# Attention: P·V product issued as two 256-query pieces, reciprocal scaling on GpSimd, sums copied one step later

## The chip, the cores and the metric

One NeuronCore of one Trainium2 chip runs the whole program. The metric is the device time of one execution in microseconds, as the median of several runs. TensorE (PE, with its weight loads shown as PEld), VectorE (DVE), ScalarE (ACT), GpSimd (POOL) and the DMA queues (SP) work in parallel, each in its own program order, and wait for each other by semaphores.

## The reference, cut to what matters

Input x is (4, 1024, 128) in fp32; there are 16 heads of 8 columns. The kernel computes attention with a distance bias, a layer norm, a mixture-of-experts layer (64 experts, top 8, plus a shared one) and a second layer norm:

```python
scores = einsum('bhqd,bhkd->bhqk', q, k) / sqrt(8)
probs  = softmax(scores - slopes[h] * |q_pos - k_pos|, axis=-1)
out    = einsum('bhqk,bhkd->bhqd', probs, v)        # the product that the change touches
x = layernorm(x + out @ W_out.T + b_out)
x = layernorm(x + ffn(x))
```

All of the change lies in the attention stage.

## The kernel before, in words

Attention is done for 16 groups of 4 heads of one batch. A group has 16 steps (256 steps in all): query half `qh` (512 queries) times key tile `kt` (128 keys). I call 8 steps of one query half a *half*, and number a step by p % 8, so that steps 0 to 7 belong to one half.

In one step TensorE does, in program order (lines 653 to 677):

- `tile_first(t0)`, `scores(p, 1)`, `tile_second(t0)`, `scores(p, 3)`. `scores` writes keys by queries for one head into one of three PSUM banks of `ring_c` (`b_bank`); the two kinds of matmul use different row halves of the array and run in pairs. A "tile" is one of 512 extra score tiles (queries by keys, 1024 wide) from which DVE takes row maxima; it is computed 24 tiles ahead.
- `p_t_v(p - 2)`, the product of probabilities and values of two steps ago: for each of 4 heads one fp32 matmul with 32 weight columns and 512 queries, into the four 32-partition strips of the bank `accum_u`. The hardware runs each as two passes, so 8 matmul rows in the trace. It accumulates over the 8 steps of a half. The values carry a column of ones, so the sums of probabilities come out beside the output.
- `transpose_u` (step 2 only): four transposes of the previous half's sums.
- `tile_first(t0+1)`, `scores(p, 0)`, `tile_second(t0+1)`, `scores(p, 2)`.
- `transpose_max` at the start of step 5: one small transpose of the next half's maxima.

I call the four scores matmuls of a step O0, O1, O2, O3 in the order in which they are issued (heads 1, 3, 0, 2), and their exponentials by the same names. O0 and O1 stand before the product, O2 and O3 behind it.

ACT takes the exponentials in the same order (`exp`, line 865), each freeing its bank. A scores matmul needs the bank of the third entry before it (`b_bank`, line 584); the list `b_list` gives the order of entries, and the transposes are entries too. ACT also copies the finished sums out of `accum_u` (`take_u`, line 849) in step 1, between the exponentials of O2 and O3; `p_t_v` of the next half, in step 2, waits for that copy (line 624). After `transpose_u`, ACT copies the transposed rows (`take_u_rows`, line 856) in step 2, between O1 and O2.

DVE does two tiles per step (`pass_a_tile`, line 1009), and in step 3 the reciprocal of the sums (`u_recip`, line 1035) after its first tile and the scaling (`u_scale`, line 1040) after its second. POOL multiplies the diagonal blocks by a correction (line 1291; steps 0 to 3 of the first half of a group and 4 to 7 of the second), splits the maxima in step 4 (`split_max`), and stages the values (`stage_v`). From step 245 on, where the tiles are over, the output projection (`at_or_pr`) runs beside the last steps; its entry at(6), in step 253, waits for `attn_done`.

The order is written out by hand; there is no planner.

Of the kernel before, what the change touches and what calls it, by code (L numbers as in the profile page):

```python
# [26 lines left out]
B, S, D, H, HD = 4, 1024, 128, 16, 8  # L27
# [3 lines left out]
HG = 4  # L31
NG = B * H // HG
NQT = S // 128
# [6 lines left out]
STEPS = 2 * NQT  # L40
HALVES = 2 * NG
LAG = 2
# [52 lines left out]
def build(nc, a, out):  # L95
# [4 lines left out]
    with ctx:  # L100
# [6 lines left out]
        def sem(name):  # L107
            return ctx.enter_context(nc.semaphore(name))
# [112 lines left out]
        parts_out = [sem("q_parts_out"), sem("k_parts_out")]  # L221
        v_full = sem("v_full")
        v_taken = sem("v_taken")
        q_bias_in = sem("q_bias_in")
        stacked = [sem(f"stacked{n}") for n in range(3)]
        corr_ld = [sem(f"corr_ld{r}") for r in range(2)]
        a_full = sem("a_full")
# [68 lines left out]
        def b_step(p):  # L296

            e = []
            if p % NQT == 5 and p // NQT + 1 < HALVES:
                e.append(("max", p // NQT + 1))  # L300
            e += [("unit", STEPS * (p // STEPS) * HG + p % STEPS * HG + h) for h in ORDER[:2]]
            if p % NQT == 2 and p >= NQT:
                e.append(("u", p // NQT - 1))
            return e + [("unit", STEPS * (p // STEPS) * HG + p % STEPS * HG + h) for h in ORDER[2:]]

        b_list = [("max", 0)] + [x for p in range(N_STEP) for x in b_step(p)] + [("u", HALVES - 1)]
        b_at = {x: n for n, x in enumerate(b_list)}
# [1 line left out]
        def last_unit(p):  # L309

            return b_at[("unit", p * HG + ORDER[-1])]
# [21 lines left out]
        def tile_of(k):  # L333

            u, r = divmod(k, GROUP_TILES // 2)
            return 4 * u + r % 8 // 2, 2 * (r // 8) + r % 2

        def paired(cols, out):

            return cols.rearrange("p (g e j) -> p g e j" if out else "p (g j e) -> p g e j", g=H // HG, e=2)  # L340

        def diag_index(s):

            qh, kt = divmod(s, NQT)
            return None if kt // 4 != qh else (s if qh == 0 else s - 8)
# [5 lines left out]
        def _(sp):  # L351
# [14 lines left out]
            def load_q_bias(buf):  # L366

                for e in range(2):
                    sp.dma_start(q_stack[64 * e:64 * e + ROWS_BIAS, buf, :, :].rearrange("p a s -> p (a s)").bitcast(f32),
                                 q_bias[:, :]).then_inc(q_bias_in, 16)  # L370

            def load_bias(g):

# [125 lines left out]
        def _(pe):  # L499
# [46 lines left out]
            def tile_first(t):  # L546

                g, k = divmod(t, GROUP_TILES)
                if k == 0:
                    pe.wait_ge(stacked[g % 3], 16 * LOADS * (g // 3 + 1))  # L550
                    pe.wait_ge(q_bias_in, 32 * min(g + 1, 3))
                if t >= 2:
                    pe.wait_ge(a_free, t - 1)
                tile_half(t, 0)
# [55 lines left out]
            def transpose_u(n):  # L610

                psum = b_bank(b_at[("u", n)])
                pe.wait_ge(u_taken, n + 1)
                for t in range(4):
                    last = nc.tensor.transpose(psum[:, 128 * t:128 * t + 128],
                                               u_sb[:, n % 2, 128 * t:128 * t + 128], ident32[:, :])
                last.then_inc(b_full, 1)

            def p_t_v(p):

                i, s = divmod(p, STEPS)
                qh, kt = divmod(s, NQT)
                if kt == 0 and p >= NQT:
                    pe.wait_ge(u_taken, p // NQT)
                if s in (0, 4):
                    pe.wait_ge(v_staged, 2 * i + s // 4 + 1)
                if diag_index(s) is not None:
                    pe.wait_ge(diag_done, 8 * i + diag_index(s) + 1)
                else:
                    pe.wait_ge(b_free, last_unit(p) + 1)  # L630
                for h in range(HG):
                    last = nc.tensor.matmul(accum_u[32 * h:32 * h + 32, :], v_stage[:, kt, h, :],  # L632
                                            probs[:, s % NP_SLOTS, h, :], start=kt == 0, stop=kt == NQT - 1)
                last.then_inc(pv_done, 1)


            pe.wait_ge(qk_taken, 2)
# [15 lines left out]
            for p in range(N_STEP):  # L653
                t0 = 2 * p + LEAD
                tiles = t0 < TILES
                if p % NQT == 5 and p // NQT + 1 < HALVES:
                    transpose_max(p // NQT + 1)
                if p % NQT == 0:
                    pe.wait_ge(max_in, 32 * (p // NQT + 1))
                if tiles:  # L660
                    tile_first(t0)
                scores(p, ORDER[0])
                if tiles:
                    tile_second(t0)
                scores(p, ORDER[1])
                if p >= LAG:
                    p_t_v(p - LAG)
                if p % NQT == 2 and p >= NQT:
                    transpose_u(p // NQT - 1)
                if tiles:  # L670
                    tile_first(t0 + 1)
                scores(p, ORDER[2])
                if tiles:
                    tile_second(t0 + 1)
                scores(p, ORDER[3])
                for kind, c in a_step(p):
                    at_or_pr(kind, c)
            for p in range(N_STEP - LAG, N_STEP):
                p_t_v(p)
            transpose_u(HALVES - 1)  # L680
            pe.wait_ge(b_free, len(b_list))

# [123 lines left out]
        def _(act):  # L806
# [58 lines left out]
            def exp(p, h):  # L865

                entry = b_at[("unit", p * HG + h)]
                act.wait_ge(b_full, entry + 1)
                nc.scalar.activation(probs[:, p % NP_SLOTS, h, :], ring_c[:, entry % 3, :], ACT.Exp).then_inc(b_free, 1)  # L869
# [7 lines left out]
            for p in range(N_STEP):  # L877
                if p % NQT == 5 and p // NQT + 1 < HALVES:
                    take_max(p // NQT + 1)
                if p >= NP_SLOTS:  # L880
                    act.wait_ge(pv_done, p - NP_SLOTS + 1)
                exp(p, ORDER[0])
                exp(p, ORDER[1])
                if p % NQT == 2 and p >= NQT:
                    take_u_rows(p // NQT - 1)
                exp(p, ORDER[2])
                if p % NQT == 1 and p >= NQT:
                    take_u(p // NQT - 1)
                exp(p, ORDER[3])

            def std_dev(n, tiles):
                act.wait_ge(var_ready, n + 1)
# [105 lines left out]
        def _(dve):  # L998
# [40 lines left out]

            def u_scale(n):  # L1040

                g, u = divmod(n, 2)
                dve.wait_ge(recip_done, n + 1)
                nc.vector.tensor_tensor(
                    attn[:, g // 4, u, :, (g % 4) * HG * HD:(g % 4 + 1) * HG * HD].rearrange("p t (h c) -> p t h c", h=HG),
                    u_rows[:, n % 2, :, 0:HD].rearrange("p (t h) c -> p t h c", t=4),
                    rden[:, n % 2, :, :].rearrange("p (t h) c -> p t h c", t=4).to_broadcast([128, 4, HG, HD]), ALU.mult
                ).then_inc(attn_done, 1)

            def add_rows(c, psum):  # L1050

# [32 lines left out]
            for p in range(N_STEP):  # L1084
                t0 = 2 * p + LEAD
                n = p // NQT - 1
                if t0 < TILES:
                    pass_a_tile(t0)
                if p % NQT == 3 and n >= 0:
                    u_recip(n)  # L1090
                if t0 < TILES:
                    pass_a_tile(t0 + 1)
                if p % NQT == 3 and n >= 0:
                    u_scale(n)
                for kind, c in a_step(p):
                    at_or_pr(kind, c)

# [136 lines left out]
        def _(pool):  # L1234
# [35 lines left out]
            for p in range(N_STEP):  # L1270
                i, s = divmod(p, STEPS)
                if p == 8:
                    pool.wait_ge(ld_res, 16 * N_CHUNK)
                    for c in range(N_CHUNK):
                        nc.gpsimd.tensor_tensor(
                            x1[:, 4 * c:4 * c + 4, :], x1[:, 4 * c:4 * c + 4, :],
                            b_out[:, :].rearrange("p (o d) -> p o d", o=1).to_broadcast([128, 4, D]),
                            ALU.add).then_inc(res_ready, 1)
                if p % NQT == 4 and p // NQT + 1 < HALVES:
                    split_max(p // NQT + 1)  # L1280
                if s == 2 and i:
                    pool.wait_ge(pv_done, STEPS * i)
                    stage_v(i, 1)
                if s == 14 and i + 1 < NG:
                    pool.wait_ge(pv_done, STEPS * i + 12)
                    stage_v(i + 1, 0)
                if diag_index(s) is not None:
                    kt4 = s % 4
                    pool.wait_ge(b_free, last_unit(p) + 1)
                    blk = probs[:, s % NP_SLOTS, :, 128 * kt4:128 * kt4 + 128]  # L1290
                    nc.gpsimd.tensor_tensor(blk, blk, corr_mul[:, (i % 4) * HG:(i % 4 + 1) * HG, :], ALU.mult  # L1291
                                            ).then_inc(diag_done, 1)
# [96 lines left out]
```

## Time and profile before

| | |
|---|---|
| median of 3 runs | 1337.66 us (1337.65 to 1340.04) |
| profiled execution | 1338.2 us, span 1336.4 us |
| PE / DVE / ACT / POOL busy | 91% / 80% / 69% / 29% of the span |
| attention steps | about 115 to 832 us of the span |
| router and experts | after that |

The profile is one execution. "Busy" is the time in which an engine had an instruction in work. For the waits, what matters is which of an engine's waits ends last before an instruction that others wait for.

### The profile page before, as it was taken

What the parts mean: (1) busy time and instruction counts of PE and PEld (TensorE: products, weight loads), DVE (VectorE), ACT (ScalarE), POOL (GpSimd) and SP (SyncE); (2) the same over time, 40 slices, a digit from 0 to 9 for tenths busy, and PEclk for the clock granted to TensorE, in tenths of its full rate; (3) what the DMA queues carried; (4) which work ended last, traced back from release to release, by engine and by line L of the source; (5) the groups of instructions that cost most, each with busy time, mean ns of one, the idle gap of its engine ahead of it and who ended that gap; (6) DMA issues with size and microseconds to landing.
All of it is one profiled execution on the core that took longest, in us unless ns stands there. A gap on an engine that the chain in (4) does not pass through costs nothing. (4 is left out here: it accounts for less than half of the span.)

```text
span 1336.4 us, 21804 instructions
## 1 busy us (share of the span) xinstructions
PE 1222.0 (91%) x6440; PEld 618.1 (46%) x6440; DVE 1066.3 (80%) x1968; ACT 920.4 (69%) x1765; POOL 387.7 (29%) x529
## 2 busy tenths in 40 slices
PE   2459999999999999999999998679999998999995
PEld 1223333333333333333333344547777765777773
DVE  3238898989898898889888965868777778877877
ACT  1135877787777777877777776656666677666665
POOL 2134312331233113311331131433333322333330
PEclk7776999999999999999999999789999999999998
DMA  7824101110211011101210000000000100100011
GB/s 250 196 98 135 41 10 49 49 41 10 49 49 42 9 49 49 47 10 43 49 46 9 5 2 10 6 16 25 25 25 25 29 15 20 29 25 25 25 52 36
DMA packets 47065, 57.47 MB, mean 43 GB/s; under 512 B 13984, under 2 KB 40480, under 8 KB 44064
## 3 DMA queue, kind: packets, MB, share of 16 engines
q1 hardware_dynamic: 46992, 56.55, 15.2%
q8 instruction: 39, 0.64, 0.2%
q14 instruction: 34, 0.28, 0.1%
HBM read 45.52 MB, written 12.85 MB: 44 GB/s over the span
## 5 line engine op out<-in xcount | busy, mean ns | idle before, releaser
L1020 DVE CUSTOM_DVE_ANT_0 junk<-ring_a,corr_add_sb 128x1024 bf16<-128x1024 f32 x512 | 608.3, 1222 | 135.3 <-PE ring_a L540 132.3
L869 ACT ACTIVATE probs<-ring_c 128x512 f32<-128x512 f32 x1024 | 537.3, 604 | 153.7 <-PE ring_c L597 152.9
L597 PE MATMUL ring_c<-q_stack,k_stack 58*128 58x512 f32 x1024 | 404.4, 466 | 0.7 <-ACT probs L869 0.7
L540 PE MATMUL ring_a<-k_stack,q_stack 56*128 56x512 f32 x1024 | 349.3, 447 | 36.7 <-DMA q_stack<-q_bias 28.0
L540 PEld LDWEIGHTS ring_a<-k_stack,q_stack 56*128 56x128 f32 x1024 | 159.0, 189 | 293.8 <-DVE row_max L1020 228.3
L632 PE MATMUL ring_c<-probs,v_stage 128*32 128x512 f32 x2048 | 274.3, 608 | 1.3 <-POOL probs L1291 1.3
L952 ACT ACTIVATE hid<-ring_c 128x512 f32<-128x512 f32 x264 | 158.0, 598 | 131.3 <-PE ring_c L750 131.3
L1179 DVE TENSOR_TENSOR hid_w<-ring_c,hid 128x512 f32<-128x512 f32 x256 | 177.1, 692 | 87.8 <-ACT hid L952 83.3
L1291 POOL TENSOR_TENSOR probs<-probs,corr_mul_sb 128x512 f32<-128x512 f32 x128 | 164.5, 1285 | 223.3 <-ACT probs L869 203.6
L597 PEld LDWEIGHTS ring_c<-q_stack,k_stack 58*128 58x128 f32 x1024 | 168.6, 185 | 87.1 <-ACT probs L869 83.2
L1184 DVE TENSOR_TENSOR hid_lo<-hid_w,hid_hi 128x512 fp32r<-128x512 f32 x264 | 182.1, 690 | 0.1
L958 ACT CAST hid_hi<-hid_w 128x512 fp32r<-128x512 f32 x264 | 161.7, 612 | 4.3 <-DVE hid_w L1179 4.0
L775 PE MATMUL ring_a<-hid_hi,w_hi 128*128 128x512 f32 x256 | 147.5, 576 | 0.0
L1320 POOL CAST w_hi<-w_raw 128x128 fp32r<-128x128 f32 x128 | 52.3, 409 | 274.2 <-DMA w_sel<-in_select 153.9
L750 PE MATMUL ring_c<-x_hi,w_hi 128*128 128x512 f32 x256 | 103.4, 404 | 5.8 <-DVE hid_w L1179 5.1
L750 PE MATMUL ring_c<-x_lo,w_hi 128*128 128x512 f32 x256 | 101.8, 398 | 0.0
L750 PE MATMUL ring_c<-x_hi,w_lo 128*128 128x512 f32 x256 | 101.8, 398 | 0.0
L775 PE MATMUL ring_a<-hid_lo,w_hi 128*128 128x512 f32 x256 | 101.4, 396 | 0.0
L775 PE MATMUL ring_a<-hid_hi,w_lo 128*128 128x512 f32 x256 | 100.5, 392 | 0.0
L753 PE MATMUL ring_c<-cw_t,w_sel 128*128 128x512 f16 x256 | 100.4, 392 | 0.0
L1322 POOL TENSOR_TENSOR w_lo<-w_raw,w_hi 128x128 fp32r<-128x128 f32 x128 | 93.6, 731 | 10.3
L1252 POOL CAST max_parts<-row_max 128x16 fp32r<-128x16 f32 x32 | 7.2, 225 | 304.7 <-DVE row_max L1020 304.7
(122 smaller groups left out, 915.6 us busy)
## 6 DMA issues: line engine op xcount, KB each, us to landing
k_stack<-k_bias SPq DMA_DIRECT2D x32, 256.0 KB
w_raw<-in_w_pairs SPq DMA_DIRECT2D x64, 128.0 KB, 2.0
k_stack<-k_parts SPq DMA_DIRECT2D x96, 64.0 KB
q_parts<-x SPq DMA_DIRECT2D x16, 256.0 KB, 3.2
k_parts<-x SPq DMA_DIRECT2D x8, 512.0 KB, 5.2
corr_add_sb<-in_corr_add SPq DMA_DIRECT2D x32, 128.0 KB, 3.5
q_stack<-q_parts SPq DMA_DIRECT2D x32, 128.0 KB
probs<-in_x_t SPq DMA_DIRECT2D x4, 512.0 KB, 5.0
```

Source lines behind the costliest of these rows:

```text
L540: return nc.tensor.matmul(ring_a[:, t % 2, 512 * half:512 * half + 512], q_stack[r:r + ROWS_A, g % 3, qt // 4, at + 128 * (qt % 4):at + 12 ...
L597: nc.tensor.matmul(psum, k_stack[r:r + ROWS_B, i % 3, h // 2, 128 * kt:128 * kt + 128], q_stack[r:r + ROWS_B, i % 3, qh, 512 * (h // 2):51 ...
L632: last = nc.tensor.matmul(accum_u[32 * h:32 * h + 32, :], v_stage[:, kt, h, :], probs[:, s % NP_SLOTS, h, :], start=kt == 0, stop=kt == NQ ...
L750: last = nc.tensor.matmul(ring_b[:, q % 2, :], w, x[:, tok:tok + 512], start=m == 0, stop=m == 2)
L775: last = nc.tensor.matmul(acc[:, q, :], w, h[:, q, :], start=start and m == 0, stop=stop and m == 2)
L869: nc.scalar.activation(probs[:, p % NP_SLOTS, h, :], ring_c[:, entry % 3, :], ACT.Exp).then_inc(b_free, 1)
L952: nc.scalar.activation(hid[:, q % 2, :], ring_b[:, q % 2, :], ACT.Silu).then_inc(h_act, 1)
L958: nc.scalar.copy(hid_hi[:, q, :], hid_w[:, q % 2, :]).then_inc(hi_done, 1)
L1020: nc.vector.tensor_tensor_reduce(out=junk[:, t % 2, :], in0=ring_a[:, t % 2, :], in1=corr_add[:, h, 896 - 128 * qt:896 - 128 * qt + S], sc ...
L1179: nc.vector.tensor_tensor(hid_w[:, q % 2, :], ring_u[:, q % 2, :], hid[:, q % 2, :], ALU.mult).then_inc(hw_done, 1)
L1184: nc.vector.tensor_tensor(hid_lo[:, q, :], hid_w[:, q % 2, :], hid_hi[:, q, :].bitcast(f32), ALU.subtract).then_inc(lo_done, 1)
L1291: nc.gpsimd.tensor_tensor(blk, blk, corr_mul[:, (i % 4) * HG:(i % 4 + 1) * HG, :], ALU.mult).then_inc(diag_done, 1)
```

## The change: what it does

Five edits, all in the attention stage:

1. `p_t_v` takes a part: each product is issued as queries 0 to 255 of all four heads and then queries 256 to 511 of all four heads, one part right after the other, at the same place in the step. The number of its matmuls and weight loads doubles, the columns are the same. Only part 0 of the first key tile sets `start`.
2. ACT's `take_u` moves from step 1 (between O2 and O3) to step 2, ahead of O0.
3. `transpose_u` moves from behind the product to behind O3 of step 2, its entry in `b_list` with it, and ACT's `take_u_rows` moves behind the exponential of O3.
4. DVE's `u_recip` moves from step 3 to step 4, and the scaling goes from DVE (step 3) to POOL (step 5). The last half's scaling stays on DVE.
5. The semaphore of the q bias loads is merged into `stacked`.

```diff
             e += [("unit", ... + h) for h in ORDER[:2]]
+            e += [("unit", ... + h) for h in ORDER[2:]]
             if p % NQT == 2 and p >= NQT:
                 e.append(("u", p // NQT - 1))
-            return e + [("unit", ... + h) for h in ORDER[2:]]
+            return e
...
-            def p_t_v(p):
+            def p_t_v(p, part):
...
+                cols = slice(256 * part, 256 * part + 256)
                 for h in range(HG):
-                    last = nc.tensor.matmul(accum_u[32 * h:32 * h + 32, :], v_stage[:, kt, h, :],
-                                            probs[:, s % NP_SLOTS, h, :], start=kt == 0, stop=kt == NQT - 1)
-                last.then_inc(pv_done, 1)
+                    last = nc.tensor.matmul(accum_u[32 * h:32 * h + 32, cols], v_stage[:, kt, h, :],
+                                            probs[:, s % NP_SLOTS, h, cols], start=kt == 0 and part == 0,
+                                            stop=kt == NQT - 1, skip_group_check=True)
+                if part == 1:
+                    last.then_inc(pv_done, 1)
...
                 if p >= LAG:
-                    p_t_v(p - LAG)
-                if p % NQT == 2 and p >= NQT:
-                    transpose_u(p // NQT - 1)
+                    p_t_v(p - LAG, 0)
+                    p_t_v(p - LAG, 1)
...
                 scores(p, ORDER[3])
+                if p % NQT == 2 and p >= NQT:
+                    transpose_u(p // NQT - 1)
...
+                if p % NQT == 2 and p >= NQT:
+                    take_u(p // NQT - 1)
                 exp(p, ORDER[0])
                 exp(p, ORDER[1])
+                exp(p, ORDER[2])
+                exp(p, ORDER[3])
                 if p % NQT == 2 and p >= NQT:
                     take_u_rows(p // NQT - 1)
-                exp(p, ORDER[2])
-                if p % NQT == 1 and p >= NQT:
-                    take_u(p // NQT - 1)
-                exp(p, ORDER[3])
...
-                if p % NQT == 3 and n >= 0:
+                if p % NQT == 4 and n >= 0:
                     u_recip(n)
...
-                if p % NQT == 3 and n >= 0:
-                    u_scale(n)
...
+                if p % NQT == 5 and p >= NQT:
+                    n = p // NQT - 1
+                    pool.wait_ge(recip_done, n + 1)
+                    nc.gpsimd.tensor_tensor(*scale_views(n), ALU.mult).then_inc(attn_done, 1)
```

`scale_views(n)` only names the three operands that `u_scale` had before.

## Rows read from the trace of the kernel before

**Rows 1.** The page, part 1: busy us (share of the span) xinstructions, by engine.

```profile
PE 1222.0 (91%) x6440; PEld 618.1 (46%) x6440; DVE 1066.3 (80%) x1968; ACT 920.4 (69%) x1765; POOL 387.7 (29%) x529
```

**Rows 2.** Windows view, one long stretch of the steps; busy (x) by engine, then PEclk.

```profile
200.00:780.00 580.00, 570.60 (x3486) 211.62 (x3486) 518.78 (x891) 458.88 (x917) 158.06 (x184) 1.00 0.14 35
```

**Rows 3.** Timeline of PE, step 1 into step 2: start us, us, engine, what.

```profile
402.25 1.06 PE L632 MATMUL ring_c<-probs,v_stage 128*32 128x512 f32 x8
403.25 0.49 PE L597 MATMUL ring_c<-q_stack,k_stack 58*128 58x512 f32 x1
...
403.83 0.49 PE L540 MATMUL ring_a<-k_stack,q_stack 56*128 56x512 f32 x1
...
404.43 0.50 PE L597 MATMUL ring_c<-q_stack,k_stack 58*128 58x512 f32 x1
404.91 1.06 PE L632 MATMUL ring_c<-probs,v_stage 128*32 128x512 f32 x8
```

**Rows 4.** Timeline of ACT, same stretch; [idle before <-releaser].

```profile
403.78 0.60 ACT L869 ACTIVATE probs<-ring_c 128x512 f32<-128x512 f32 x1 [0.55 <-PE ring_c L597]
404.28 0.58 ACT L854 COPY u_sb<-ring_c 128x512 f32<-128x512 f32 x1
404.74 1.60 ACT L869 ACTIVATE probs<-ring_c 128x512 f32<-128x512 f32 x3
```

**Rows 5.** Line L854 (the copy), who waited for it: us in total, times.

```profile
PEld ring_c L632: 8.9, 30
```

**Rows 6.** Timeline of PE, step 2 to step 5 of a group's second half.

```profile
408.10 1.06 PE L632 MATMUL ring_c<-probs,v_stage 128*32 128x512 f32 x8
...
410.71 1.06 PE L632 MATMUL ring_c<-probs,v_stage 128*32 128x512 f32 x8
...
413.81 1.06 PE L632 MATMUL ring_c<-probs,v_stage 128*32 128x512 f32 x8
```

**Rows 7.** Timeline of PE, step 4 to step 5 of the next group's first half.

```profile
432.74 1.07 PE L632 MATMUL ring_c<-probs,v_stage 128*32 128x512 f32 x8
...
434.76 0.27 PE L606 MATMUL ring_c<-ident_sb,max_parts 128*32 128x128 f32 x1 [0.29 <-POOL max_parts L1254]
435.45 0.49 PE L540 MATMUL ring_a<-k_stack,q_stack 56*128 56x512 f32 x1 [0.43 <-DVE row_max L1020]
...
436.12 1.06 PE L632 MATMUL ring_c<-probs,v_stage 128*32 128x512 f32 x8
```

**Rows 8.** Timeline of DVE, the same steps.

```profile
433.04 1.21 DVE L1044 TENSOR_TENSOR attn<-u_rows,rden 128x128 f32<-128x128 f32 x1
434.18 1.21 DVE L1020 CUSTOM_DVE_ANT_0 junk<-ring_a,corr_add_sb 128x1024 bf16<-128x1024 f32 x1
```

**Rows 9.** Timeline of POOL, the same steps.

```profile
432.83 1.28 POOL L1291 TENSOR_TENSOR probs<-probs,corr_mul_sb 128x512 f32<-128x512 f32 x1 [1.32 <-PE ring_c L597]
```

**Rows 10.** Line L1044 and line L1259: duration ns min/median/max, first and last start us.

```profile
L1044 DVE TENSOR_TENSOR attn<-u_rows,rden x32: 285/293/1216, 145.2 to 832.6; 128x128 f32<-128x128 f32 x32
...
L1259 POOL TENSOR_TENSOR v_stage<-v_all,b_v x32: 450/464/468, 97.1 to 783.1; 128x128 f32<-128x128 f32 x32
```

**Rows 11.** Line L632: min/median/max; then a short window that holds the first four.

```profile
L632 PE MATMUL ring_c<-probs,v_stage x2048: 592/617/1061, 115.5 to 829.5; 128*32 128x512 f32 x187
...
402.25 0.64 PE L632 MATMUL ring_c<-probs,v_stage 128*32 128x512 f32 x4
```

**Rows 12.** Line L567: min/median/max; and eight of its matmuls in the timeline.

```profile
L567 PE MATMUL ring_a<-w_out,a_t x56: 275/275/377, 795.3 to 824.1; 128*128 128x128 f32 x56
...
806.67 1.06 PE L567 MATMUL ring_a<-w_out,a_t 128*128 128x128 f32 x8
```

**Rows 13.** Groups by line: weight loads of the product.

```profile
L632 PEld LDWEIGHTS ring_c<-probs,v_stage 128*32 128x32 f32 x2048 | 40.4, 108 | 69.1 <-issue 52.4 <-ACT u_sb L854 8.9 <-ACT probs L869 5.7
```

**Rows 14.** Timeline of all engines around at(6).

```profile
818.79 1.28 POOL L1291 TENSOR_TENSOR probs<-probs,corr_mul_sb 128x512 f32<-128x512 f32 x1 [29.78 <-ACT probs L869]
...
820.36 0.66 PE L561 MATMUL ring_a<-ident_sb,attn 128*128 128x128 f32 x4
```

More of the change, by code:

```diff
@@ L223, in build @@
         v_taken = sem("v_taken")
-        q_bias_in = sem("q_bias_in")
         stacked = [sem(f"stacked{n}") for n in range(3)]
@@ L301, in b_step @@
             e += [("unit", STEPS * (p // STEPS) * HG + p % STEPS * HG + h) for h in ORDER[:2]]
+            e += [("unit", STEPS * (p // STEPS) * HG + p % STEPS * HG + h) for h in ORDER[2:]]
             if p % NQT == 2 and p >= NQT:
                 e.append(("u", p // NQT - 1))
-            return e + [("unit", STEPS * (p // STEPS) * HG + p % STEPS * HG + h) for h in ORDER[2:]]
+            return e
         b_list = [("max", 0)] + [x for p in range(N_STEP) for x in b_step(p)] + [("u", HALVES - 1)]
@@ L336, in tile_of, with scale_views @@
             return 4 * u + r % 8 // 2, 2 * (r // 8) + r % 2
+        def scale_views(n):
+            g, u = divmod(n, 2)
+            return (attn[:, g // 4, u, :, (g % 4) * HG * HD:(g % 4 + 1) * HG * HD].rearrange("p t (h c) -> p t h c", h=HG),
+                    u_rows[:, n % 2, :, 0:HD].rearrange("p (t h) c -> p t h c", t=4),
+                    rden[:, n % 2, :, :].rearrange("p (t h) c -> p t h c", t=4).to_broadcast([128, 4, HG, HD]))
         def paired(cols, out):
@@ L369, in load_q_bias @@
                     sp.dma_start(q_stack[64 * e:64 * e + ROWS_BIAS, buf, :, :].rearrange("p a s -> p (a s)").bitcast(f32),
-                                 q_bias[:, :]).then_inc(q_bias_in, 16)
+                                 q_bias[:, :]).then_inc(stacked[buf], 16)
             def load_bias(g):
@@ L549, in tile_first @@
                 if k == 0:
-                    pe.wait_ge(stacked[g % 3], 16 * LOADS * (g // 3 + 1))
-                    pe.wait_ge(q_bias_in, 32 * min(g + 1, 3))
+                    pe.wait_ge(stacked[g % 3], 16 * (LOADS * (g // 3 + 1) + 2))
                 if t >= 2:
@@ L617, in transpose_u @@
                 last.then_inc(b_full, 1)
-            def p_t_v(p):
+            def p_t_v(p, part):
                 i, s = divmod(p, STEPS)
                 qh, kt = divmod(s, NQT)
[L623 to L630, printed above, removed]
-                for h in range(HG):
-                    last = nc.tensor.matmul(accum_u[32 * h:32 * h + 32, :], v_stage[:, kt, h, :],
-                                            probs[:, s % NP_SLOTS, h, :], start=kt == 0, stop=kt == NQT - 1)
-                last.then_inc(pv_done, 1)
+                if part == 0:
+                    if kt == 0 and p >= NQT:
+                        pe.wait_ge(u_taken, p // NQT)
+                    if s in (0, 4):
+                        pe.wait_ge(v_staged, 2 * i + s // 4 + 1)
+                    if diag_index(s) is not None:
+                        pe.wait_ge(diag_done, 8 * i + diag_index(s) + 1)
+                    else:
+                        pe.wait_ge(b_free, last_unit(p) + 1)
+                cols = slice(256 * part, 256 * part + 256)
+                for h in range(HG):
+                    last = nc.tensor.matmul(accum_u[32 * h:32 * h + 32, cols], v_stage[:, kt, h, :],
[3 more added lines that the diff above has]
+                    last.then_inc(pv_done, 1)
             pe.wait_ge(qk_taken, 2)
@@ L678, in _ @@
             for p in range(N_STEP - LAG, N_STEP):
-                p_t_v(p)
+                p_t_v(p, 0)
+                p_t_v(p, 1)
             transpose_u(HALVES - 1)
@@ L1040, in u_scale @@
             def u_scale(n):
-                g, u = divmod(n, 2)
                 dve.wait_ge(recip_done, n + 1)
[L1044 to L1048, printed above, removed]
+                nc.vector.tensor_tensor(*scale_views(n), ALU.mult).then_inc(attn_done, 1)
             def add_rows(c, psum):
```

## The prediction

> **What bounds the kernel now.** I read the page's first part first: PE is busy 91% of the span, DVE 80%, ACT 69% [rows 1]. In the stretch from 200 to 780 us, where the attention steps run steadily, PE shows 570.6 of 580 us, DVE 518.8, ACT 458.9, at the full clock of 2.4 GHz [rows 2]. That makes PE look like the bound, but matmul rows overlap, so I went to the timeline of one step.
>
> From one product of probabilities and values to the next, the times of PE and ACT link into a loop [rows 3, 4]:
>
> - product starts 402.25, O2 starts 403.25: 1.00 us
> - O2 starts 403.25, its exponential starts 403.78: 0.53
> - that exponential lasts 0.60 and ends at 404.38
> - O1 of the next step needs the bank that O2 used (third entry before it). It starts 404.43: 0.05
> - O1 to the next product: 404.43 to 404.91 is 0.48. Of this 0.05 is the wait for the copy of the sums: the copy runs 404.28 to 404.86. Without it, 0.43.
>
> The sum is 1.00 + 0.53 + 0.60 + 0.05 + 0.43 = 2.61 us, and that is the distance of ordinary products (408.10 to 410.71) [rows 6]. So neither PE nor ACT alone is the bound; the steps turn in a loop through both. Everything that lengthens the product, or delays its start, is paid in full. What DVE or POOL do costs nothing as long as they do not enter this loop.
>
> They enter at one place. Step 4 to step 5 takes 413.81 - 410.71 = 3.10 us in the second half of a group [rows 6], but 436.12 - 432.74 = 3.38 us in the first half [rows 7]. In the latter the tile matmul at 435.45 waited 0.43 us for DVE. DVE's tile ran 434.18 to 435.39, and it was late because the scaling before it took 1.21 us [rows 8] instead of 0.29; the line's smallest time is 285 ns, its largest 1216 [rows 10]. The long ones lie beside POOL's correction, which ran 432.83 to 434.11 [rows 9].
>
> **The change, part by part.**
>
> *A. The copy of the sums, one exponential later.* Before, ACT does exp O2, copy, exp O3. After: exp O2, exp O3, copy. Exp O3 takes the copy's place at 404.28; instructions on ACT follow each other by 0.50 (403.78 to 404.28), so the copy starts 404.78, ends 405.36, and PE sees it 0.05 later, at 405.41 [rows 3, 4]. The product of step 2 started 404.91. It now starts 0.50 later. Nothing can cover this: PE's next instruction in order is the product, O1 is already done, and behind the product stand O2, O3 and the tiles, which wait with it. The trace already shows PE waiting for this copy, 30 times, at its old place [rows 5]. ACT's own later work (exp O0, exp O1 of step 2) keeps its times and is done long before O2.
>
> *B. The transposes of the sums, behind O3.* Before, they stand between the product and O2 and lengthen step 2 to step 3 to 408.10 - 404.91 = 3.19, that is 2.61 and 0.58 [rows 3, 6]. After, O2 follows the product at once and the transposes run while ACT takes the exponentials. But they are now an entry between O3 and the next O0, so the next O1 needs the bank of O3 instead of O2, one exponential later: 1.00 + 0.53 + 0.50 + 0.60 + 0.05 + 0.43 = 3.11. On PE's own side: product 1.00, the O2 and O3 pairs 0.58 (403.25 to 403.83), transposes 0.58, O0 to the product 404.91 - 403.83 = 1.08 less the waits in it (about 0.3): 2.94, with a further turn of the array's layout about 0.1 more. Both come below 3.11 or at it; I take 3.11. Gain 0.08.
>
> A and B together: +0.50 - 0.08 = +0.42 per half. It applies to the 30 halves whose step 2 lies where the tiles run; in the last one (step 250), PE is kept busy by the output projection and the copy is early enough. 30 x 0.42 = **+12.6 us**.
>
> *C. Scaling and reciprocal off DVE's step 3.* The 1.21 us scaling goes and with it the 0.43 us wait. The first half's step 4 then runs like the second half's: 3.10 instead of 3.38 [rows 6, 7]. Next in line is the maxima transpose, which waited 0.29 for POOL but starts at 434.76, and then O1's bank: by the loop with one more entry it is due 0.50 after the ordinary one, again 3.11. So 0.28 goes, in the first halves of groups 1 to 15: 15 x 0.28 = **-4.2 us**. The reciprocal in step 4 (0.25) may find POOL busy and take as long as the scaling did at worst; it stands behind the tile that PE needs next, so I count nothing, and at most the same 4.2 back. POOL's scaling should cost about 0.46, the time of its staging instruction of the same size [rows 10]. In step 5 it stands ahead of the correction in second halves only; the corrected block is needed two steps later, and POOL is idle more than a microsecond before each correction ([rows 9] shows 1.32). Nothing.
>
> *D. Each product in two pieces.* Columns stay, matmuls and weight loads double from 8 to 16. No row shows four strips with 256 columns, so I bound it. The first four matmuls begin within 0.64 - 0.617 = 0.02 us, some 6.7 ns apart; all eight end after 1.06 with the last 0.592 long, so it began at 0.47, and one pass takes 0.45 us for 512 columns [rows 3, 11]. The projection's fp32 matmuls with 128 columns follow each other by (1.06 - 0.275)/7 = 0.112 us [rows 12]; four of these make 0.449. So time goes by columns almost alone, and four passes of 256 cost what two of 512 do: 0. If instead the issue of eight more matmuls shows, it is 8 x 6.7 ns = 0.053 per step. If the pieces of neighbouring strips run into each other better than the long passes, the same 0.053 could be won. A weight load takes 0.108 [rows 13] and has a pass of 0.23 to hide behind; if two more of them stood open it would be 0.22. I take +0.01, close to the projection's row: 256 x 0.01 = **+2.6 us**; ends -13.6 and +13.6, and far out +56.
>
> Here a rule of the Trainium skill speaks against the change: TensorEngine Tiling (Array Packing), section Performance Considerations, Instruction Overhead, says that each matmul carries some 60 cycles whatever its width. Paid one after the other by eight more matmuls at 2.4 GHz this would be an estimated 0.2 us a step, 51 us in all, and the time 1400. The starts 6.7 ns apart say that four strips share such a cost.
>
> *E. The end.* at(6) starts at 820.36. POOL's scaling now follows its correction, which ends 818.79 + 1.28 = 820.07, so attn is there at about 820.53 + 0.05 [rows 10, 14]: **+0.2 us**. The merged semaphore: nothing, the same loads have landed long before.
>
> Sum: 12.6 - 4.2 + 2.6 + 0.2 = +11.2 us on the profiled execution of 1338.2, so 1349.4. The median is 0.5 below the profiled one: about **1349 us**.
>
> **The rivals.**
>
> 1. *The issue of the doubled matmuls shows.* D is 13.6 instead of 2.6: 1360. For it: the 6.7 ns steps are real, and the pass is a little longer than the columns alone (0.453 against 4 x 0.112). Against: the projection's short matmuls show next to nothing.
> 2. *Weight loads stand open.* D is up to 56: about 1403. For it: the product's weights are used once per 256 columns now. Against: in the trace the second pass's loads run during the first.
> 3. *The other side: the pieces run closer than the long passes.* If a strip's next pass need not wait for the last of the four strips, a product gets shorter; at 0.053 per step it brings -13.6, and with A, B, C and E (+8.6) the time is 1333. It decides from 0.034 us per step. Its place is the start of the passes inside the product. Against: the same columns must still stream, and the projection's row shows no such gain.
> 4. *The delay of A is hidden in part and the kernel stays where it is* (PE refills the loop, or the reciprocal costs C its gain but A is half as large): within 0.2%, 1338.
>
> The change surely does what it says: the moved copy cannot be skipped.
>
> **How the numbers follow.** My forecast (1344 to 1354) has 0.62, rival 1 0.20, rival 2 0.04, rival 3 0.09, rival 4 0.05. A difference within 0.2% (2.7 us) cannot be told from none. Faster 0.09, same 0.05, slower 0.86. The range runs from 1342 to 1361: below it lie rivals 3 and 4, above it rival 2.
>
> **What would show it.** In the profile after: the product of step 2 starts behind the copy, and the weight loads' wait for u_sb grows from 8.9 us to some 24; step 1 to 2 takes 3.15 instead of 2.66; step 2 to 3 takes 3.11; step 4 to 5 takes 3.10 in both halves and DVE's 1.21 us scalings are gone; product to O2 stays at 1.00 to 1.01, and ordinary steps at 2.61 to 2.62. I am wrong if ordinary steps move by more than 0.02 (rivals 1 to 3), or if step 1 to 2 does not grow.

## The result, and the profile after

| | before | after |
|---|---|---|
| median of 5 runs, us | 1337.66 (1336.42 to 1340.04) | 1347.14 (1345.64 to 1354.42) |
| ratio after / before | | 1.0081, 95% interval 1.0052 to 1.0110 |
| profiled execution, span | 1338.2, 1336.4 | 1345.64, 1343.8 |

The changed kernel is 0.8% slower; 1349 was predicted. The ratio and its interval, here and below, come from all the runs but one slow one of the kernel before (1828.66 us, beside the fifth to seventh experiment, at a granted clock of 0.552). The two medians alone, 9.5 us apart, give 1.0071. The profiled execution after is its fastest run, and its steps began early: its first product starts at 113.31, before at 115.53. From the start of the first product to the start of the last it is 836.63 - 113.31 = 723.3 us after and 829.02 - 115.53 = 713.5 before, 9.8 more. What follows takes the same (1343.8 - 836.6 = 507.2 against 507.4).

The page and the windows view, the same lines as [rows 1, 2], of the kernel after:

```profile
PE 1224.9 (91%) x8488; PEld 686.8 (51%) x8488; DVE 1051.3 (78%) x1937; ACT 920.2 (68%) x1765; POOL 398.1 (30%) x560
...
200.00:780.00 580.00, 564.82 (x5085) 264.67 (x5081) 497.47 (x853) 452.19 (x905) 161.93 (x207) 1.00 0.14 35
```

PE, DVE and ACT are less busy in the same 580 us than before, at the same clock. Only POOL (161.9 us instead of 158.1, the scaling) and the weight loads, PEld (264.7 instead of 211.6, their number in the product doubled), are busier, and neither is near the 580. So the loop turns more slowly. Who waited for line L866, the copy of the sums, says where (answers to [rows 5], 8.9 us; microseconds in all, then times):

```profile
PEld ring_c L640: 23.5, 30
PE ring_c L640: 14.1, 30
```

PE from the product of step 0 to O1 and the product of step 3, of the kernel after (answers to [rows 3, 6]):

```profile
401.25 1.07 PE L640 MATMUL ring_c<-probs,v_stage 128*32 128x256 f32 x16
...
403.86 1.07 PE L640 MATMUL ring_c<-probs,v_stage 128*32 128x256 f32 x16
...
406.06 0.49 PE L603 MATMUL ring_c<-q_stack,k_stack 58*128 58x512 f32 x1
407.02 1.07 PE L640 MATMUL ring_c<-probs,v_stage 128*32 128x256 f32 x16 [0.47 <-ACT u_sb L866]
...
408.69 0.66 PE L621 MATMUL ring_c<-ident_sb,u_sb 128*128 128x128 f32 x4
...
409.70 0.50 PE L603 MATMUL ring_c<-q_stack,k_stack 58*128 58x512 f32 x1
410.13 1.07 PE L640 MATMUL ring_c<-probs,v_stage 128*32 128x256 f32 x16
```

O1 of step 2 starts at 406.06 and the product only at 407.02: 0.96 us instead of 0.48. ACT shows what it waited for (answers to [rows 4]):

```profile
405.41 1.08 ACT L881 ACTIVATE probs<-ring_c 128x512 f32<-128x512 f32 x2 [0.55 <-PE ring_c L603]
406.38 0.59 ACT L866 COPY u_sb<-ring_c 128x512 f32<-128x512 f32 x1
406.84 1.12 ACT L881 ACTIVATE probs<-ring_c 128x512 f32<-128x512 f32 x2
408.57 1.08 ACT L881 ACTIVATE probs<-ring_c 128x512 f32<-128x512 f32 x2 [0.60 <-PE ring_c L603]
```

Two exponentials, then the copy until 406.97, then PE at 407.02. ACT does O0 and O1 of step 2 and then has nothing until 408.57. The pair at 408.57 is O2 and O3 of step 2. It ends at 409.65, and O1 of step 3 starts at 409.70: with the transposes behind O3, O1 waits for the exponential of O3, as part B of the prediction has it.

A first half's step 4 (answers to [rows 7]): PE no longer waits for DVE, and the next product follows 3.10 later.

```profile
390.27 1.07 PE L640 MATMUL ring_c<-probs,v_stage 128*32 128x256 f32 x16
...
392.23 0.27 PE L612 MATMUL ring_c<-ident_sb,max_parts 128*32 128x128 f32 x1 [0.23 <-POOL max_parts L1259]
...
393.37 1.07 PE L640 MATMUL ring_c<-probs,v_stage 128*32 128x256 f32 x16
```

The scaling on POOL, by lines (answers to [rows 10]):

```profile
L1289 POOL TENSOR_TENSOR attn<-u_rows,rden 128x128 f32<-128x128 f32 x31 | 12.7, 409 | 0.0
```

For all kernels below I took the distances between the starts of products, in us; each is the median over a step's occurrences that start between 150 and 780 us, in one profiled execution. "1 to 2" is from the product of step 1 to that of step 2; ordinary is 6 to 7. The last column is the distance from the start of the first product to the start of the last, which leaves out when the steps begin.

| kernel | ordinary | 1 to 2 | 2 to 3 | 4 to 5, first half | 4 to 5, second half | 5 to 6 | first to last |
|---|---|---|---|---|---|---|---|
| before | 2.612 | 2.663 | 3.196 | 3.378 | 3.095 | 2.613 | 713.5 |
| after | 2.621 | 3.158 | 3.103 | 3.103 | 3.110 | 2.622 | 723.3 |
| copy only | 2.611 | 3.150 | 3.202 | 3.375 | 3.096 | 2.613 | 728.5 |
| transposes only | 2.612 | 2.662 | 3.105 | 3.377 | 3.098 | 2.613 | 709.9 |
| scaling only | 2.614 | 2.662 | 3.200 | 3.101 | 3.101 | 2.607 | 710.2 |
| two pieces only | 2.622 | 2.668 | 3.207 | 3.374 | 3.112 | 2.618 | 715.2 |
| four pieces only | 2.628 | 2.679 | 3.217 | 3.370 | 3.123 | 2.625 | 721.6 |
| change, copy back | 2.620 | 2.670 | 3.110 | 3.113 | 3.106 | 2.618 | 708.8 |
| transposes and scaling | 2.612 | 2.662 | 3.106 | 3.100 | 3.100 | 2.607 | 706.5 |
| the same, maxima moved | 2.616 | 2.663 | 3.106 | 2.608 | 2.616 | 2.828 | 699.1 |
| the same, copy earlier | 2.614 | 2.701 | 3.104 | 2.609 | 2.615 | 2.825 | 699.3 |

### The profile page after: what moved, and what is told of

It reads as the page before. It is cut to its first block and busy times, and to the rows that moved or that the text cites. A ratio compares the mean times of both kernels' runs of the same rounds, so it can differ in the third digit from the quotient of the medians.

```text
span 1343.8 us, 25870 instructions
## 1 busy us (share of the span) xinstructions
PE 1224.9 (91%) x8488; PEld 686.8 (51%) x8488; DVE 1051.3 (78%) x1937; ACT 920.2 (68%) x1765; POOL 398.1 (30%) x560
## 5 line engine op out<-in xcount | busy, mean ns | idle before, releaser
L640 PE MATMUL ring_c<-probs,v_stage 128*32 128x256 f32 x4096 | 275.6, 387 | 15.4 <-ACT u_sb L866 14.1
L640 PEld LDWEIGHTS ring_c<-probs,v_stage 128*32 128x32 f32 x4096 | 107.2, 109 | 126.4 <-issue 46.0
```

The costliest lines, as they stand in the source:

```text
L640: last = nc.tensor.matmul(accum_u[32 * h:32 * h + 32, cols], v_stage[:, kt, h, :], probs[:, s % NP_SLOTS, h, cols], start=kt == 0 and part ...
```

## The experiments

Each difference of medians is against the kernel before, measured beside it on the same chip (its median there is 1337.7 for the first seven, 1339.55 for the last two). The fifth edit, the merged semaphore, was not tried alone.

**Each edit alone.** Four kernels, each the kernel before with one of the edits.

*The copy.*

```diff
+                if p % NQT == 2 and p >= NQT:
+                    take_u(p // NQT - 1)
                 exp(p, ORDER[0])
...
                 exp(p, ORDER[2])
-                if p % NQT == 1 and p >= NQT:
-                    take_u(p // NQT - 1)
                 exp(p, ORDER[3])
```

> The kernel before with only the copy of the sums moved behind exp O3 (ahead of O0 of step 2). My theory: the product of step 2 starts 0.50 us later in 30 halves and nothing takes it back, +15.0 us, ratio 1.011; step 1 to 2 takes 3.16 instead of 2.66, step 2 to 3 stays at 3.19. Rival (the loop refills, because ACT has done exp O0 and O1 before O2 arrives): step 2 to 3 gets shorter by up to 0.3 and the whole costs under 6 us.

Measured 1352.54, ratio 1.0108 (1.0087 to 1.0130): +14.8 us. Step 1 to 2 is 3.15, step 2 to 3 stays at 3.20, and first to last product is 15.0 us longer. The products of steps 1 to 3 in this kernel:

```profile
408.22 1.06 PE L632 MATMUL ring_c<-probs,v_stage 128*32 128x512 f32 x8
411.37 1.06 PE L632 MATMUL ring_c<-probs,v_stage 128*32 128x512 f32 x8 [0.47 <-ACT u_sb L854]
414.58 1.06 PE L632 MATMUL ring_c<-probs,v_stage 128*32 128x512 f32 x8
```

The delay is paid in full, and nothing refills: ACT had done its work ahead, but the next thing it can do hangs on PE's O2, which stands behind the late product. The rival falls.

*The transposes.*

```diff
                 if p >= LAG:
                     p_t_v(p - LAG)
-                if p % NQT == 2 and p >= NQT:
-                    transpose_u(p // NQT - 1)
...
                 scores(p, ORDER[3])
+                if p % NQT == 2 and p >= NQT:
+                    transpose_u(p // NQT - 1)
```

(with the entry in `b_list` and `take_u_rows` moved likewise)

> The kernel before with only the transposes of the sums and the copy of their rows moved behind O3. My theory: step 2 to 3 goes from 3.19 to 3.11 us, bound by the bank of O3 and no longer by the transposes themselves, 31 x 0.08 = -2.5 us. Rival: the 0.58 us of the transposes is hidden whole, step 2 to 3 falls towards 2.7 and the gain is about 15 us.

Measured 1334.27, ratio 0.9982 (0.9967 to 0.9998): -3.4 us. Step 2 to 3 is 3.105 instead of 3.196, 31 x 0.091 = 2.8 us; first to last product is 3.5 us shorter, 0.9 of it in the first of the 16 groups. The 0.58 us of the transposes is hidden, but one exponential (0.49) takes its place in the loop.

*The scaling.* `u_recip` in step 4, the multiply on POOL in step 5, as in the change.

> The kernel before with only the reciprocal moved to step 4 and the scaling to POOL in step 5. My theory: step 4 to 5 of first halves goes from 3.38 to 3.10 us, 15 x 0.28 = -4.2 us, all else stays. Rival (POOL's scaling delays its correction or the reciprocal finds POOL busy): no gain or a loss.

Measured 1335.24, ratio 0.9981 (0.9966 to 0.9996): -2.5 us, where the steps say 15 x 0.277 = -4.2 and first to last product -3.3; all lie in the interval. First halves now have the 3.10 of second halves:

```profile
430.20 1.07 PE L639 MATMUL ring_c<-probs,v_stage 128*32 128x512 f32 x8
...
432.17 0.27 PE L613 MATMUL ring_c<-ident_sb,max_parts 128*32 128x128 f32 x1 [0.24 <-POOL max_parts L1259]
...
433.31 1.06 PE L639 MATMUL ring_c<-probs,v_stage 128*32 128x512 f32 x8
```

*The pieces.*

```diff
+                for part in range(2):
+                    cols = slice(256 * part, 256 * part + 256)
...
+                        last = nc.tensor.matmul(accum_u[32 * h:32 * h + 32, cols], ...
```

> The kernel before with only the product cut into two 256-query pieces. My theory: ordinary steps 2.61 to 2.62, +0.005 to +0.01 per step, +1 to +2.6 us. Rival (each added group of four matmuls costs its issue, 0.027 us): +0.05 per step, +13.6 us.

Measured 1339.62, ratio 1.0014 (0.9998 to 1.0030): +1.9 us, which cannot be told from nothing. Of the steps in the table one is 0.004 shorter and the others are 0.005 to 0.017 longer; first to last product is 1.7 us longer, 0.007 a step. The whole product, 16 matmuls instead of 8, ends after 1.071 us instead of 1.065.

**Four pieces.** The same with `range(4)` and 128 queries each, to make visible what each further piece costs.

> The kernel before with the product cut into four 128-query pieces: 32 matmuls and 32 weight loads in place of 8 and 8. My theory (time goes by columns, each pass adds only 2 to 3 ns): +0.02 us per step, about +5 us. Rival (the weight loads of 0.108 us no longer hide behind passes of about 0.11 us): +0.1 us or more per step, +25 us or more.

Measured 1341.87, ratio 1.0036 (1.0018 to 1.0054): +4.2 us for 32 matmuls instead of 8. Short windows on one product of the kernel after, each cutting off behind one more group of four, and one product of the kernel with four pieces:

```profile
401.25 0.42 PE L640 MATMUL ring_c<-probs,v_stage 128*32 128x256 f32 x4
401.25 0.64 PE L640 MATMUL ring_c<-probs,v_stage 128*32 128x256 f32 x8
401.25 0.85 PE L640 MATMUL ring_c<-probs,v_stage 128*32 128x256 f32 x12
```

```profile
400.83 1.08 PE L634 MATMUL ring_c<-probs,v_stage 128*32 128x128 f32 x32
```

Each later pass of 256 queries adds 0.21 to 0.22 us, and 32 matmuls of 128 end in 1.08. Time goes by columns; a quarter of the length costs a quarter of the time, and neither the 16 nor the 32 weight loads of 0.11 us stand open. The rival with open loads falls.

First to last product is 8.2 us longer here, not 4.2, but 4.4 of it lies in the first group of this one execution; the others take about 0.25 more each, 0.016 a step, which over 256 steps is the +4 us of the medians. In that first group PE stood idle 2.47 us for DVE, and the granted clock of the stretch behind fell to 0.58 (windows view):

```profile
125.00:130.00 5.00, 2.63 (x39) 1.39 (x38) 1.98 (x3) 2.82 (x7) 3.03 (x5) 0.99 0.34 88
130.00:138.00 8.00, 7.68 (x83) 5.30 (x83) 5.13 (x11) 3.50 (x7) 8.00 (x7) 0.58 0.02 4
```

Why DVE was late there was not looked into, and no other execution of this kernel has a trace, so whether the pieces have a part in it stays open.

**The change without its costly part.** The changed kernel with the copy back between O2 and O3:

```diff
-                if p % NQT == 2 and p >= NQT:
-                    take_u(p // NQT - 1)
                 exp(p, ORDER[0])
                 exp(p, ORDER[1])
                 exp(p, ORDER[2])
+                if p % NQT == 1 and p >= NQT:
+                    take_u(p // NQT - 1)
                 exp(p, ORDER[3])
```

> The changed kernel with the copy of the sums back in step 1, between exp O2 and O3; all the rest as changed. My theory: the delay of 0.50 us in 30 halves goes, 1347 - 15 = 1332 us, faster than both kernels. Rival (the pieces or the GpSimd scaling carry the loss): it stays above 1340.

Measured 1332.84, ratio 0.9970 (0.9955 to 0.9986): -4.8 us. One line, moved by one exponential, turns the loss into a gain. The kernel before with only the transposes and the scaling (no pieces, copy in its old place):

> The kernel before with the transposes behind O3 and the scaling on POOL, with neither the copy moved nor the product cut. My theory: -2.5 - 4.2 = -6.7 us, ratio 0.995, some 1 to 2 us below the kernel that also has the pieces. Rival (the two edits gain from the same slack): no more than -4.2 us.

Measured 1331.79, ratio 0.9952 (0.9939 to 0.9965): -5.9 us, the sum of -3.4 and -2.5. The two edits add up; they do not share slack. First to last product is 7.0 us shorter, and 2.3 us shorter than with the pieces; the medians differ by 1, less than their intervals can tell.

**A version from the loop.** The loop says that an entry between O2 and the next O1 costs a whole exponential, since O1 then needs the bank of O3. The maxima's transpose stands there, though its own time on PE is about 0.2 us. On top of the last kernel:

```diff
-                if p % NQT == 5 and p // NQT + 1 < HALVES:
-                    transpose_max(p // NQT + 1)
...
                     p_t_v(p - LAG)
+                if p % NQT == 5 and p // NQT + 1 < HALVES:
+                    transpose_max(p // NQT + 1)
```

(with the entry in `b_list` between O1 and O2, and `take_max` behind exp O1)

> The kernel without copy move and pieces (transposes behind O3, scaling on POOL), and the transpose of the maxima moved from the start of step 5 to behind its product, its bank entry between O1 and O2. My theory (any entry between O2 and the next O1 costs one exponential, 0.49 us, and one between O1 and O2 costs only its time on PE): step 4 to 5 falls from 3.10 to 2.61, step 5 to 6 grows from 2.61 to about 2.83, 31 x 0.27 = -8.4 us, about 1323. Rival (the loop is bound by something else in step 4, POOL's split or DVE's tile): step 4 to 5 stays above 2.8 and the gain is under 3 us.

Measured 1326.83, ratio 0.9891 (0.9870 to 0.9912): -12.7 us against the kernel before in this call. PE and ACT of this kernel:

```profile
409.21 1.07 PE L640 MATMUL ring_c<-probs,v_stage 128*32 128x512 f32 x8
...
411.82 1.06 PE L640 MATMUL ring_c<-probs,v_stage 128*32 128x512 f32 x8
412.82 0.28 PE L614 MATMUL ring_c<-ident_sb,max_parts 128*32 128x128 f32 x1
...
414.65 1.07 PE L640 MATMUL ring_c<-probs,v_stage 128*32 128x512 f32 x8
```

```profile
413.14 0.26 ACT L855 COPY max_rows<-ring_c 32x128 f32<-32x128 f32 x1 [0.33 <-PE ring_c L614]
```

Step 4 to 5 is 2.61, step 5 to 6 is 2.83, as the loop had it: 31 x 0.27 = 8.4 us by the steps, and first to last product is 7.4 us shorter than without the move. The time expected was about 1323; measured against the kernel before, the step from ratio 0.9952 to 0.9891 is 8.2 us. ACT's copy of the maxima fits into its idle time behind the product. Last, the copy of the sums ahead of exp O2, to take away the 0.05 us that the product of step 2 still waits:

```diff
+                if p % NQT == 1 and p >= NQT:
+                    take_u(p // NQT - 1)
                 exp(p, ORDER[2])
-                if p % NQT == 1 and p >= NQT:
-                    take_u(p // NQT - 1)
```

> The kernel of the maxima move, with the copy of the sums one exponential earlier still: step 1, ahead of exp O2. My theory: the 0.05 us that the product of step 2 waits goes, but the copy can begin only at the product's end and pushes exp O2 back by about 0.05, so step 1 to 2 stays at 2.66: no change. Rival (the copy fits into ACT's idle time ahead of exp O2): 2.61, -1.5 us. Second rival (the product's end comes later than the rows say): a loss of several us.

Measured 1322.73, ratio 0.9878 (0.9858 to 0.9899). Its interval and that of the kernel without this edit overlap. Step 1 to 2 was to stay at 2.66 and is 2.70, and first to last product is 699.3 us against 699.1: the steps gained nothing. From the product of step 1 on, ACT without and with this edit:

```profile
402.37 0.60 ACT L877 ACTIVATE probs<-ring_c 128x512 f32<-128x512 f32 x1 [0.54 <-PE ring_c L605]
402.86 0.58 ACT L862 COPY u_sb<-ring_c 128x512 f32<-128x512 f32 x1
```

```profile
396.71 0.59 ACT L862 COPY u_sb<-ring_c 128x512 f32<-128x512 f32 x1
397.19 2.08 ACT L877 ACTIVATE probs<-ring_c 128x512 f32<-128x512 f32 x4
```

The product of step 1 starts at 400.83 without and at 395.58 with it, so exp O2 starts 1.54 us behind it without and 1.61 with: 0.07 to 0.08 later, not 0.05. PE's wait for the copy is gone (without this edit the weight loads waited 8.8 us for it in all), but the later exponential costs more than that. The lower median is not explained by this edit; the last section has a candidate.

## Why the prediction was right

- **The loop** (product, O2, its exponential, the next O1: 2.61 us) held in all kernels. It gave the size of each edit, and a further one.
- **A, the copy:** predicted +0.50 per half, measured 3.158 - 2.663 = +0.495 in the change and +0.487 alone; the weight loads' wait was forecast at about 24 us and is 23.5.
- **B, the transposes:** predicted step 2 to 3 of 3.11, measured 3.103. Alone it gave 0.091 instead of 0.08. O3's exponential ends at 409.65 and O1 starts at 409.70, which shows the wait itself.
- **C, the scaling:** predicted 3.10 in both halves, measured 3.103 and 3.110. I counted nothing for POOL and for the reciprocal; POOL's scaling takes 0.41 (I had 0.46), the reciprocal 0.25 at most, and between 200 and 780 us PE's wait for POOL before the maxima's transpose is 3.0 us in all, before it was 3.8.
- **D, the pieces:** taken at +0.01 per step, measured 0.007, where the bounds were -0.05 and +0.05 with 0.22 far out. The nearest row, the projection's 0.112 us for 128 columns, was the right guide. The Trainium skill, TensorEngine Tiling (Array Packing), section Performance Considerations, Instruction Overhead, says "Each matmul has ~60 cycle overhead on TRN2"; added one by one, as the prediction worked it out, that would have been some 50 us too much, and no run here shows such a sum.
- **E, the end:** +0.2 us forecast for at(6); in the kernel after it starts at 827.99 behind a wait of 0.15 us for POOL's scaling.
- **The merged semaphore:** counted as nothing and not tried alone. The four other edits alone make the steps 15.0 - 3.5 - 3.3 + 1.7 = 9.9 us longer and the whole change 9.8, so nothing is left for it there.
- **Sum:** +11.2 on a profiled execution. By medians the edits alone give +14.8, -3.4, -2.5, +1.9 = +10.8; the change as a whole +9.5. The differences are within the spread of the runs. By the steps, A and B together are 11.5 instead of 12.6, C gave 0.9 less than counted and D cost 0.9 less, and these last two cancel: that much of the agreement is luck.

What I had not allowed for is the spread itself. The changed kernel's own runs lie 9 us apart, and I compared a sum with a median of three.

## What to carry to other kernels

Where no engine is full, follow one buffer round: from the instruction that is late, to what freed its bank, to what that waited for, until the chain closes. Its length is the step. In this case an edit cost or gained what it did to that chain, or to another engine's wait that entered it, and where an extra entry stands in a ring of three buffers matters more than how long it takes (0.58 us of transposes hidden, 0.49 of an exponential paid in their place). A small copy that another engine's in-order queue waits for must not be late: one place later cost 14.8 us here. One place earlier than it stood gained nothing in the steps, because there it delayed an exponential of the loop.

## What the runs showed of the hardware that I had not expected

- A product in four strips does not care about the length of its matmuls: 8 of 512, 16 of 256 and 32 of 128 columns end in 1.06, 1.07 and 1.08 us.
- The start of the steps moves from one profiled execution to another. The first product starts at 113.31 to 119.90 us over the eleven of them, one of each kernel:

```profile
113.31 1.93 PE L640 MATMUL ring_c<-probs,v_stage 128*32 128x256 f32 x16
```

```profile
119.90 1.93 PE L640 MATMUL ring_c<-probs,v_stage 128*32 128x512 f32 x8
```

The first is the kernel after, the second that with the maxima moved. These 6.6 us are as large as most effects here, so distances between products within one trace say more about an edit than one execution's time. What moves the start was not looked into. The start makes up 5.0 of the 5.4 us between the profiled executions of the last two kernels: the first product starts at 119.90 and 114.90, and the times are 1327.8 and 1322.43. Whether it also explains the 4 us between their medians was not tried.
- The first product takes 1.93 us in both rows above, where ordinary ones take 1.07, in pieces or not. Between 113 and 116 us the granted clock is 0.50, the lower of the two levels (1.2 GHz), in the kernel before and in the kernel after.
